# Attention stage of a macaron kernel: prologue in another order, and the next block's tasks three chunks later

### Which function is being tuned?

```python
x = x + 0.5 * ffn(layernorm(x))
x = x + attention(layernorm(x))
x = x + 0.5 * ffn(layernorm(x))

def attention(x):                     # H = 16 heads of HD = 8
    q, k, v = silu(x @ Wq), l2_norm(silu(x @ Wk)), x @ Wv     # k normed per head
    f, gamma = sigmoid(x @ Wf1 @ Wf2), -sigmoid(x @ Wgamma)
    a = k * gamma * f
    for t in range(512):              # one state S per batch and head
        S = S * f[t]
        S = S + k[t] * (a[t] @ S + v[t])
        o[t] = q[t] @ S
    o = layernorm(o * sigmoid(x @ Wog1 @ Wog2)) * norm_w
    return o @ Wo
```

### What does the change do?

The tasks for block `j` are placed `LATE` = 3 chunks later wherever a chain runs (i >= 0); in the prologue the u banks are opened before the first turns, k, q and norm of block 1 come after A of block 0, and the rows of quarters 2 and 3 are added on VectorE in place of GpSimd and turned in iterations 0 and 1. `inverse_norms`, `f`, `og`, `make_k` and the two X tasks get the slots shown. Bodies that were only moved into helpers (`silu_k`, `silu_q`, `spread_norms`) are not shown again.

```diff
+LATE = 3
+        def late(i):
+            return LATE if i >= 0 else 0
...
-        turn_bank = [p1[0], p1[1], p2[0], p2[1], po, p2[1], po, po]
+        turn_bank = [p1[0], p1[1], p2[0], p2[1], po, po, p2[1], p2[1]]
...
 TensorE
+            open_banks()
             turn(0)
             turn(1)
-            open_banks()
             for i in range(-2, NBK):
...
-                        if c == 0:
+                        if c == 0 and b != 1:
                             k_pass(b)
-                        if c == 1:
+                        if c == 1 and b != 1:
                             q_pass(b)
...
                         if c == 4:
-                            norm_pass(b, (1, 2))
+                            if b == 1:
+                                k_pass(b)
+                                q_pass(b)
+                            norm_pass(b, range(4) if b == 1 else (1, 2))
...
-                        if c == 10:
+                        if c == (10 if i < 0 else 12):
                             f_pass(b)
-                        if c == 11:
+                        if c == 12:
                             kinv_pass(b, (0, 1))
-                        if c == 12:
+                        if c == 13:
                             kinv_pass(b, (2, 3))
                             if i == -2:
                                 turn(2)
                                 turn(3)
-                            if i == -1:
-                                turn(4)
-                                turn(5)
-                        if i == 0 and c in (10, 12):
-                            turn(6 if c == 10 else 7)
-                        if c == 15:
-                            v_pass(b)
+                        if i == 0 and c in (7, 9):
+                            turn(4 if c == 7 else 5)
+                        if i == 1 and c in (13, 15):
+                            turn(6 if c == 13 else 7)
...
-                        if c == 2:
+                        if c == 2 + late(i):
                             pa13_pass(j)
-                        if c == 3:
+                        if c == 3 + late(i):
                             pa2_pass(j)
-                        if c == 5:
+                        if c == 5 + late(i):
                             pb2_pass(j)
-                        if c == 6:
+                        if c == 6 + late(i):
                             pb0_pass(j)
-                        if c == 7:
+                        if c == 7 + late(i):
                             pb13_pass(j)
-                        if c == 13:
+                        if c == (13 if i < 0 else 15):
                             og_pass(j)
+                    if exists(b) and c == 15:
+                        v_pass(b)
...
 ScalarE
-                        elif exists(j):
+                        elif exists(j) and i < 0:
                             x_to_bank(j, 0)
+                    if exists(j) and i >= 0 and c == 15:
+                        x_to_bank(j, 0)
...
-                        if c == 12 and i < 0:
-                            normalise(i + 3)
-                            columns(2 * i + 6)
-                            columns(2 * i + 7)
-                        if c == 8 and i == 0:
+                        if c == 12 and i == -2:
+                            normalise(1)
+                            columns(2)
+                            columns(3)
+                        if c == 3 and i == 0:
+                            normalise(2)
+                        if i == 0 and c in (8, 10):
+                            columns(4 if c == 8 else 5)
+                        if c == 3 and i == 1:
                             normalise(3)
-                        if c == 10 and i == 0:
-                            columns(6)
-                        if c == 12 and i == 0:
-                            columns(7)
+                        if i == 1 and c in (14, 15):
+                            columns(6 if c == 14 else 7)
...
-                        if c == 3:                       # spread A, 4 and 5 likewise
+                        if c == 3 + late(i):
                             ...
+                            if j == 0:
+                                silu_k(1)
+                                silu_q(1)
...
-                        if c == (7 if j == 0 else 8):
+                        if c == 7 + late(i):
                             halves(j)
-                        if c == 7:                       # spread B, pb2 and pb0
...
-                        if c == 8:                       # spread B, pb13
+                        if c == 8 + late(i):
...
 GpSimd
-            pool.wait_ge(zero, 1)
-            pool.wait_ge(rank_added, 2)
-            add_rank(2)
-            add_rank(3)
...
 VectorE
             add_rank(1)
             statistics(2, (1,))
+            add_rank(2)
...
-                        for s, part in {5: ((0, 0),), 6: ((0, 1),), 7: ((1, 0), (1, 1)), 8: ((2, 0), (2, 1))}.get(c, ()):
+                        for s, part in {5: ((0, 0),), 6: ((0, 1),), 7: ((1, 0), (1, 1)), 8: ((2, 0), (2, 1))}.get(c - 2 if i >= 0 else c, ()):
                             solve_X(j, j % 2, s, part)
                     if exists(b):
-                        if c == 7:
+                        if c == (9 if b == 1 else 7):
                             inverse_norms(b, 0)
-                        if c == 10:
+                        if c == (10 if i < 0 else 11):
                             inverse_norms(b, 1)
...
-                        if c == 13:
+                        if c == (13 if i < 0 else 14) and b != 1:
                             make_k(b, b % 2)
+                        if c == 0 and b == 2:
+                            make_k(1, 1)
                         if c == 15:
                             if i == -2:
-                                dve.wait_ge(pool_added, 2)
+                                add_rank(3)
                                 statistics(3, (2, 3))
```

More of the change, by code:

```diff
@@ L904, in attention_core @@
         S = ps("ps_states", [P, SLOTS, HD, NB])
-        rank_step = sem("rank_step")
         rank_added = sem("last_rank_added")
-        pool_added = sem("last_rank_added_by_pool")
         measured = sem("rows_measured")
@@ L968, in attention_core @@
         block = ctx.enter_context(nc.Block(no_gpsimd_drain=True))
-        turn_bank = [p1[0], p1[1], p2[0], p2[1], po[:, :, :].rearrange("p b t -> p (b t)"), p2[1],
-                     po[:, :, :].rearrange("p b t -> p (b t)"), po[:, :, :].rearrange("p b t -> p (b t)")]
+        flat_po = po[:, :, :].rearrange("p b t -> p (b t)")
+        turn_bank = [p1[0], p1[1], p2[0], p2[1], flat_po, flat_po, p2[1], p2[1]]
         K1 = {n: m + 1 for m, n in enumerate(("k", "q", "norm", "gamma", "f", "kinv"))}
@@ L1063, in turn @@
                 pe.wait_ge(rows_ready, n // 2 + 1)
[L1064 to L1067, removed]
+                if n == 6:
+                    pe.wait_ge(act2, act2_count(2, "pb13"))
+                if n in (5, 7):
+                    pe.wait_ge(cols_ready, n)
                 for j in range(4):
@@ L1078, in q_pass @@
                 if b == 1:
-                    pe.wait_ge(act1, act1_count(0, "f"))
+                    pe.wait_ge(act2, act2_count(0, "pa2"))
                 if b >= 2:
@@ L1117, in pa13_pass @@
             def pa13_pass(j):
-                pe.wait_ge(cols_ready, 4 if j == 0 else 6)
+                pe.wait_ge(cols_ready, 4 if j < 3 else 8)
                 if j:
@@ L1125, in pa2_pass @@
             def pa2_pass(j):
-                if exists(j + 1):
+                if j == 0:
+                    pe.wait_ge(act1, act1_count(0, "f"))
+                elif exists(j + 1):
                     pe.wait_ge(act1, act1_count(j + 1, "q"))
@@ L1138, in pb0_pass @@
                 pe.wait_ge(act2, act2_count(j, "pa2"))
+                if j == 0:
+                    pe.wait_ge(act1, act1_count(1, "q"))
                 mm(p1[1][:, :], hs, flat(pb[0][:, :, :])).then_inc(pass2, 1)
@@ L1171, in collect @@
                     if h == 0:
-                        pe.wait_ge(cols_ready, 8)
+                        pe.wait_ge(cols_ready, 6)
                         wait(pe, o_read, i)
@@ L1213, in _ @@
                     if exists(b):
-                        if c == 0:
+                        if c == 0 and b != 1:
                             k_pass(b)
-                        if c == 1:
+                        if c == 1 and b != 1:
                             q_pass(b)
-                        if c == 3:
+                        if c == 3 and b != 1:
                             norm_pass(b, (0,))
                         if c == 4:
-                            norm_pass(b, (1, 2))
-                        if c == 5:
+                            if b == 1:
+                                k_pass(b)
+                                q_pass(b)
+                            norm_pass(b, range(4) if b == 1 else (1, 2))
```

(52 more changed lines are left out.)

### Where does the old version spend its time?

The page is one execution under the profiler, slowest core; times in us unless marked ns, Lnnn a source line. Parts: engine busy times, 40 slices in busy tenths (PEclk is TensorE's granted clock), DMA queues, the critical chain, the costliest instruction groups (busy, mean ns, idle before and its releaser), DMA issues. The chain is left out here.

```text
span 817.7 us, 9120 instructions
## 1 busy us (share of the span) xinstructions
PE 577.2 (71%) x2735; PEld 403.4 (49%) x2735; DVE 478.0 (58%) x1261; ACT 282.7 (35%) x516; POOL 578.1 (71%) x574
## 2 busy tenths in 40 slices
PE   2536999995575687787687877787780049999960
PEld 2523777774343445444445444564580027777750
DVE  5664333332843587888887887999868012432334
ACT  1113233231367465454645462431141013323310
POOL 1767777766369969898897989845216777777572
PEclk9999999998567689999998999998965569999985
DMA  9913455641404040404040413220120134546517
GB/s 313 408 60 107 129 159 160 194 139 42 103 0 116 1 103 14 115 2 116 8 109 13 103 42 75 59 59 0 40 65 32 51 112 128 160 128 193 167 44 208
DMA packets 79120, 83.35 MB, mean 102 GB/s; under 512 B 7540, under 2 KB 67619, under 8 KB 76000
## 3 DMA queue, kind: packets, MB, share of 16 engines
q1 hardware_dynamic: 70880, 66.49, 29.1%
q0 software_dynamic: 8192, 16.29, 5.9%
HBM read 53.90 MB, written 29.36 MB: 102 GB/s over the span
## 5 line engine op out<-in xcount | busy, mean ns | idle before, releaser
L1044 PE MATMUL att_ps_u<-att_Y_S,constants 128*128 128x256 f32 x256 | 94.2, 451 | 64.7 <-DVE att_Y_S L1596 64.1
L1044 PEld LDWEIGHTS att_ps_u<-att_Y_S,constants 128*128 128x128 f32 x256 | 41.2, 200 | 126.8 <-DVE att_Y_S L1596 124.6
L307 POOL DMA_INDIRECT dispatched_rows<-first_normalised,first_slot x64 | 67.0, 1047 | 39.9 <-DVE first_slot L667 21.9
L307 POOL DMA_INDIRECT dispatched_rows<-second_normalised,second_slot x64 | 66.4, 1037 | 40.8 <-DVE second_slot L667 21.6
L316 POOL DMA_INDIRECT expert_outputs<-second_y,second_put_rows x64 | 68.9, 1077 | 25.1 <-issue 18.5
L316 POOL DMA_INDIRECT expert_outputs<-first_y,first_put_rows x64 | 69.0, 1078 | 23.8 <-issue 18.3
L1612 DVE TENSOR_TENSOR att_Y_S<-att_ps_u,att_K_bar 128x256 f32<-128x256 f32 x128 | 54.0, 422 | 50.3 <-PE att_ps_u L1044 49.5
L553 ACT ACTIVATE second_hT<-second_bank 128x512 f32<-128x512 f32 x64 | 37.9, 597 | 110.1 <-PE second_bank L446 110.1
L1044 PE MATMUL att_ps_o<-att_Z_S,constants 128*128 128x256 f32 x256 | 74.5, 390 | 0.0
L1614 DVE TENSOR_REDUCE att_ps_states<-att_Y_S 128x64 f32<-128x320 f32 x128 | 63.3, 495 | 4.4
L1596 DVE TENSOR_TENSOR att_Y_S<-att_Y_and_decay,att_ps_states 128x320 f32<-128x320 f32 x128 | 62.3, 486 | 5.4 <-DVE att_ps_states L1614 0.5
(11 more groups left out here) (311 smaller groups left out, 1231.7 us busy)
## 6 DMA issues: line engine op xcount, KB each, us to landing
att_X_spread<-spread_columns SPq DMA_DIRECT2D x16, 1024.0 KB, 6.9
first_w<-in_L_ffn_w SPq DMA_DIRECT2D x32, 256.0 KB, 3.4
second_w<-in_L_ffn_w SPq DMA_DIRECT2D x32, 256.0 KB, 3.3
dispatched_rows<-first_expert_rows SPq DMA_DIRECT2D x4, 1024.0 KB, 9.2
expert_outputs<-first_expert_rows SPq DMA_DIRECT2D x4, 1024.0 KB, 16.2
first_expert_rows<-dispatched_rows SPq DMA_DIRECT2D x16, 256.0 KB, 3.9
second_expert_rows<-dispatched_rows SPq DMA_DIRECT2D x16, 256.0 KB, 3.9
second_normalised<-expert_outputs SPq DMA_DIRECT2D x8, 512.0 KB, 6.5
```

The costliest lines, as they stand in the source:

```text
L307: nc.gpsimd.indirect_dma_start(out=g.xe_dram, out_offset=bass.IndirectOffsetOnAxis(ap=R.slot[:, k, t:t + 1], axis=0), in_=xn[:, t, :], in_ ...
L1044: return nc.tensor.matmul(out, w, x, start=start, stop=stop, skip_group_check=not (start and stop))
```

### How long did it take before?

| | us |
|---|---|
| time, median of 3 | 820.14 |
| the profiled execution: time | 819.52 |
| the profiled execution: span | 817.7 |
| first and last start of the 128 K multiplications of the chain (L1612) | 266.8, 580.0 |
| busy: TensorE, VectorE, ScalarE, GpSimd | 577.2, 478.0, 282.7, 578.1 |
| granted TensorE clock, mean of the span, share of full speed | 0.888 |

### Did it help?

The edit cost 2.8% of the run time.

The changed kernel takes 843.69 us (median of 4 runs, 842.57 to 845.18) against 820.6 us before (818.51 to 821.22): ratio 1.0277, 95% interval 1.0261 to 1.0293. It is 23.1 us slower.

What follows compares the result with a forecast made beforehand. The prediction took the attention to be bound by latency, a prologue and then a chain of 128 chunks; prologue 6.5, block 0 3.5, blocks 1 to 6 -2.5 and block 7 -3 gave 4.5 us gained, 815.5 us, range 806 to 823.

Steps and rivals of the forecast that it cites:

- the term for blocks 1 to 6: Chain, blocks 1 to 6: GpSimd's loop hardly shortened, last chunk more crowded, half balanced by shorter waits; 2.5 us lost.
- loop through GpSimd: Blocks 1 to 6: products, A and B, outputs, products again; shifted as a whole and so hardly shortened.
- The prologue: Before the chain: bank opening and quarter 2's normalising leave the path, row sums leave GpSimd; 6.5 us gained.
- The clock: Prologue: less of it would run at the full clock, counted against the gain; no size of its own.
- Block 0's stall: Fourth chunk of block 0, 6.49 us after the third, waiting for GpSimd's a·k products: would go, 4.2 us gained.
- The 0.7 us for the k product of block 1: Block 0: the k product of block 1 moves into the chain; 0.7 us lost.
- The term for the whole block: Block 0: 4.2 us from the stall less 0.7 us for the k product; 3.5 us gained.
- The og pass beside the v pass: Last chunk, blocks 1 to 6: og joins v where TensorE was already full; about 0.8 us more per block.
- Block 7: End of the attention: gating for the output projection three chunks later, 6.8 us against 3.6 us slack; 3 us lost.
- The way to the other side: Crowded last chunk and B's wait for X cost a microsecond each in seven blocks: 824 us; slower had chance 0.15.
- The main sum: Whole kernel: 6.5 + 3.5 - 2.5 - 3 = 4.5 us gained, 815.5 us.

### Why was the prediction wrong?

**The step that failed** was the term for blocks 1 to 6, given as 2.5 us lost. They lost 27.8 us (231.0 to 258.9 us). It rested on the step that a loop through GpSimd sets the length of a block, so that moving the tasks together would move the loop and cost next to nothing. In the profiled executions the change gained 8.4 us ahead of the chain and lost 1.2 us in block 0, 27.8 in blocks 1 to 6, 0.9 in block 7 and 1.6 behind the chain, 23.1 us in all. The main cause of the measured outcome: the shifted list puts the copies of the solved X ahead of the first spread of B on ScalarE, and both now stand right behind the gamma sigmoid, whose slot was not shifted. TensorE, in program order, sits in the pass that waits for that spread, and the chain's matmul is behind it. The twelfth chunk of a block (slot 11) came 4.5 to 5.7 us after the eleventh in blocks 1 to 5 and 3.3 to 3.4 us in blocks 0 and 6, in place of 2.27. With the X copies alone put back behind the first two spreads the kernel took 827.8 us in place of 843.7: 15.9 us of the 23.1. With gamma moved behind the spreads as well, that step fell to between 2.25 and 2.27 us in blocks 1 to 5, which shows the rest of that wait's mechanism, but the kernel took 842.7 us, because X and the coefficients then came late to the next block.

**The prologue**, forecast to save 6.5 us, moved the chain's start up by 8.4 us (266.8 to 258.4). Right in mechanism: opening the u banks left the path (3.75 us at 207.69, when TensorE was idle), the k pass began 2.5 us earlier (218.82 against 221.30), and normalising quarter 2 left it too. Small sums on VectorE that had stretched to 2.22 us at 220.45 beside GpSimd's row sums took 0.17, though VectorE's own row sums took 6.53 us at 229.74 beside GpSimd's products. The clock went the other way than forecast: the mean granted clock of the prologue was 0.74 (204 to 258.4 us) against 0.67 (204 to 266.8). With the new prologue alone the kernel took 817.75 us against 820.96 before: 3.2 us reached the total, as block 0 then waited longer.

**Block 0's stall**, forecast to give 4.2 us, gave it: the step into the fourth chunk fell from 6.49 to 2.27 us. With the new prologue and no shift it grew to 11.81 us, as the chain starts 8.8 us earlier and the pass that takes GpSimd's products of block 1 only 3.5 (271.47 against 274.93). The 0.7 us for the k product of block 1 was not paid, since VectorE was waiting for the first matmul anyway (2.11 us idle before 258.39). The term for the whole block, 3.5 us gained, failed all the same: block 0 took 44.5 us in place of 43.3, as its later chunks lost more than the stall gave back, most of it the steps into slots 6, 10 and 11 (1.0, 1.8 and 1.0 us).

**The loop through GpSimd** was taken to be what sets the length of a block. In the changed kernel it did not: over the chain TensorE waited 0.7 us for a·k products, against 8.3 us before the change, and 14.1 us for spreads of B. The loop came back as a limit when those spreads came later still: with gamma alone moved behind the first of them, TensorE waited 6.1 us for a·k products again and the kernel took 843.0 us. GpSimd's idle time does not tell these apart; it waited 50.0 us for spreads of B in the changed kernel and 56.0 us with gamma moved, against 25.7 before. The forecast asked how the loop moves and not what each shifted task meets on its engine at its new place.

**The og pass beside the v pass** was forecast at 0.8 us a block before anything balanced it. The step into each block grew by 0.65 us (2.36 to 3.01), 4.5 us over seven. With og moved to the slot before and the X copies back, that step fell back to 2.36 us, and the kernel took 825.7 us against 827.8: about half of it may have reached the total.

**TensorE's clock** was left out of the sum for the chain, without a reason. The shift takes the a·k passes out of slots 2 and 3 and stacks them on the norm passes in slot 5. There the granted clock of the changed kernel was down at 0.51 (399.3 to 405.9 us), which is the lower of its two levels, 1.2 of 2.4 GHz, and the a·k pass took 2.05 us in place of 1.1 and the step into slot 6 3.84 in place of 2.27. The stacking itself cost nothing: in block 4 of the same execution the clock was 1.00, the a·k pass took 1.11 us and that step 2.27. What kept the clock up in that one block is not known. With the X copies back the granted clock was 0.70 over slots 3 to 6 in blocks 1 to 5; filler matmuls in slots 2 to 4 held it at 1.00 in four of seven blocks of one execution, and in blocks 1, 2 and 5 the step into slot 6 was then 2.27 us in place of 3.84. In the median of the runs the filler gained 2.3 us, which is no more than its runs scatter. The wait at the twelfth chunk also took the clock down behind it: slots 12 and 13 cost 4.3 us more than before the change, and nothing more once the X copies were back.

**Block 7** was forecast to lose 3 us to a late gating; it lost 0.9 us (38.8 to 39.7), with 1.5 us at the second chunk, where the projection waited 1.02 us for GpSimd.

**The way to the other side** that was named had the right place: the crowded last chunk and B's wait for the solved X. It was priced at a microsecond for each of the two places in each of seven blocks, with 4 us lost in block 7 and 5 gained by the prologue, was given as 824 us, and had a chance of 0.15; by these prices, with the 3.5 us of block 0, it comes to 829.6 us. (The main sum comes to 815.6 in place of 815.5.) The wait cost 2.3 us a block (16.0 us in slot 11 over seven blocks), and in the changed kernel it was not the solving that came last: X was solved at 371.88 in block 2 and ScalarE came to it at 372.82, after a table load of 1.28 us and a sigmoid. With gamma alone moved away, the copies, which then start when X is solved, still cost about 1.0 us a block at the same place (7.3 us over seven). The switch of tables takes 1.28 us by the Trainium skill too, "ScalarE: Activation LUTs", section What ACT_TABLE_LOAD costs, which adds a drain of 1.38 us; the trace agrees on the load but shows no drain, and the measurement decides here: in the prologue an activation ended at 222.96 and the next, in another table, began at 224.27.

What stays open: the kernel with the X copies back is still 6.8 us slower than before. Slots 0, 6 and 11 cost it 18.2 us more than before and slot 3 7.8 us less, each read from one profiled execution, and the clock's part varies from run to run, so no shares of the 6.8 us are settled.

### What carries over to other kernels?

When a group of tasks is moved along a fixed schedule, write down for every engine what stands right ahead of each moved task at its new place, above all tasks that did not move with it: here one sigmoid with a table load and two copies in front of one small spread cost 2.3 us of a chain whose step is 2.27 us. Price a wait by all that stands behind it in program order, and then ask what the pause does to TensorE's clock, here, moving two copies won 10.6 us at the wait itself and 4.7 us in the two chunks behind it. A slack found on one side of a task (ready early) says nothing of its deadline on the other: both moves together took the wait away and were no faster.

### What was not expected of the hardware?

With a wait of up to 2.3 us on TensorE at the second q·k pass (the pass that the first spread of B holds up) the granted clock from the K multiplication of slot 9 to that of slot 13 averaged 0.74 to 0.86 in blocks 1 to 5, and in blocks 2, 3 and 5 both of the next two chunks were lengthened; with the X copies put back and a wait of 1.3 us it was 1.00 over the same stretch in the same blocks (slots 12 and 13 in all: 41.6 against 36.9 us). The wait alone does not decide it: before the change, without such a wait, the stretch had 0.91, 1.00, 1.00, 0.90 and 1.00. VectorE's row sums, eight instructions of two SBUF operands, took 2.18 us alone and 6.53 us at 229.74, while GpSimd ran its products. The Trainium skill, "GPSIMD Engine Reference", section Specifications, says that the two share SBUF interfaces and contend when a VectorE instruction has two SBUF inputs; the trace agrees, with a factor of 3.0 here. GpSimd's first products took 1.30, 1.13 and 1.44 us there against 1.27, 1.08 and 1.48 before the change, so it was VectorE that waited.
